# Adding the causal diagonal mask on VectorE in the score banks, in place of TensorE's mask products

**Profile.** One profiled execution on the slowest core, in us unless ns is written; L12 is line 12 of the kernel. 1 busy time (PEld: TensorE's weight loads), 2 busy tenths in 40 slices (PEclk: granted clock), 3 DMA queues, 4 the chain that ended last, 5 costly groups with the idle time before them and its releaser, 6 DMA issues.

```text
span 2952.9 us, 70309 instructions
## 1 busy us (share of the span) xinstructions
PE 2550.9 (86%) x27016; PEld 2025.4 (69%) x27016; DVE 1888.0 (64%) x3236; ACT 1765.8 (60%) x4949; POOL 1178.3 (40%) x732
## 2 busy tenths in 40 slices
PE   4888888888859998999989998999878888888885
PEld 3676766676647776777767776777667676676764
DVE  5667666666556665666656665666567676666663
ACT  3676777767635554555545554555466767776773
POOL 6877767676430000000010000000198776766761
PEclk7999999999979999999999999999999999999998
DMA  4111111111010000000000000000011111111111
GB/s 119 30 30 29 28 30 27 34 27 30 20 41 9 7 4 6 12 8 7 1 13 8 7 4 13 9 7 4 1 25 29 30 26 30 27 33 29 28 30 34
DMA packets 81798, 65.28 MB, mean 22 GB/s; under 512 B 38983, under 2 KB 64371, under 8 KB 81523
## 3 DMA queue, kind: packets, MB, share of 16 engines
q1 hardware_dynamic: 81523, 61.57, 8.6%
HBM read 10.17 MB, written 2.10 MB: 4 GB/s over the span
## 4 chain that ended last, share of the span: by engine, by line
PE 58%; ACT 14%; issue 12%; DVE 12%; DMA 1%; SPq 1%; POOL 0%; DVEq 0%; POOLq 0%; ACTq 0%
PE ps_z L893 8%; PE ps_qk L860 7%; ACT probs L492 6%; PE ps_v L879 4%; PE ps_z L289 4%; PE ps_z L339 3%; PE ps_w L918 3%; PE ps_s L316 3%; PE ps_w L909 2%; PE ps_qk L245 2%; DVE ca_nmax L1214 2%; PE ps_w L923 2%; PE ps_t L879 2%; PE ps_v L245 2%; DVE t L648 2%
## 5 line engine op out<-in xcount | busy, mean ns | idle before, releaser
L492 ACT ACTIVATE probs<-ps_s,nmax 128x128 f32<-128x128 f32 x1024 | 359.8, 380 | 112.7 <-DVE nmax L671 112.0
L768 POOL TENSOR_TENSOR rn<-ss,minus_half 128x16 f32<-128x16 f32 x128 | 373.6, 2918 | 67.9 <-DVE ss L660 63.4
L762 POOL TENSOR_TENSOR t<-t 128x1024 f32<-128x1024 f32 x128 | 303.3, 2370 | 173.6 <-DVE t L648 173.6
L1053 ACT COPY ca_pt<-ps_t 128x128 f32<-128x128 f32 (+3 forms) x384 | 163.2, 425 | 332.0 <-PE ps_t L879 331.8
L893 PE MATMUL ps_z<-ca_pt,va 128*64 128x128 f32 x4608 | 307.2, 278 | 0.0
L860 PE MATMUL ps_qk<-qm 64*128 64x512 f32 (+2 forms) x1152 | 278.1, 367 | 5.8 <-ACT ca_p L1077 5.8
L860 PE MATMUL ps_s<-qm 64*128 64x512 f32 (+2 forms) x1152 | 277.9, 367 | 0.0
L893 PEld LDWEIGHTS ps_z<-ca_pt,va 128*64 128x64 f32 x4608 | 246.3, 136 | 42.2 <-issue 37.5
L1303 POOL TENSOR_SCALAR xn<-x,ca_mv,ca_rstd 128x128 f32<-128x128 f32 x32 | 24.9, 793 | 619.4 <-PE ps_qk L934 619.3
L1077 ACT ACTIVATE ca_p<-ps_qk,ca_nmax 128x128 f32<-128x128 f32 (+7 forms) x256 | 189.9, 742 | 114.4 <-DVE ca_nmax L1214 111.5
L1171 DVE COPY ca_pt<-ps_v 128x512 f32<-128x512 f32 (+3 forms) x384 | 236.8, 617 | 31.9 <-PE ps_v L879 29.4
(11 more groups left out here) (194 smaller groups left out, 6946.8 us busy)
## 6 DMA issues: line engine op xcount, KB each, us to landing
v_mix<-v_cur SPq DMA_DIRECT2D x248, 128.0 KB, 2.3
m_cur<-m_sb SPq DMA_DIRECT2D x32, 256.0 KB, 2.5
h<-y SPq DMA_DIRECT2D x32, 128.0 KB
h<-y SPq DMA_DIRECT2D x32, 127.0 KB
result<-x SPq DMA_DIRECT2D x4, 512.0 KB, 4.2
x<-in_x_in SPq DMA_DIRECT2D x4, 448.0 KB, 7.0
cos_t<-in_rot_cos SPq DMA_DIRECT2D x2, 512.0 KB, 5.6
sin_t<-in_rot_sin SPq DMA_DIRECT2D x2, 512.0 KB, 6.0
```

The lines of the kernel that those rows point to most:

```text
L492: e = sc.activation(probs[:, h, :], ps_s[:, P * h:P * h + P], ACT.Exp, bias=nmax[:, v % 2, h:h + 1], accum_out=rsum[:, v % 2, h:h + 1])
L762: g.tensor_tensor(t1[:, s % 2, :, :, :], t1[:, s % 2, :, :, :], t2[:, :, :, :], ALU.add)\
L768: g.tensor_tensor(rn[:, :], ss[:, :], minus_half[:, :], ALU.pow).then_inc(S["powered"], 1)
L1053: sc.copy(ca_pt[:, i % 2, h, GROUP * g:k1, :], ps_t[:, 0:P * (k1 - GROUP * g)])\
```

**Timings so far.**

| what | value |
|---|---|
| time, median of 3 runs | 2954.12 us (2951.55 to 2954.7) |
| the profiled execution's own time / its span | 2954.9 us / 2952.9 us |
| causal stage, 860 to 2125 us | 1265 us |
| busy in it: TensorE / VectorE / ScalarE | 1192.74 / 823.73 / 660.20 us |
| mask products at L867 | 1024 matmuls, first at 867.5 us, last at 2114.8 us |
| granted TensorE clock in the causal stage | 0.98 |

**Reference program.**

```python
scores = jnp.einsum('bqhc,bshc->bhqs', q, k) / jnp.sqrt(d_head)
causal_mask = jnp.triu(jnp.ones((seq, seq), dtype=bool), k=1)
scores = jnp.where(causal_mask, MASK_FILL, scores)
probs = jax.nn.softmax(scores, axis=-1)
z = jnp.einsum('bhqs,bshc->bqhc', probs, v)
out = jnp.einsum('bqhc,chd->bqd', z, W_out) + b_out
```

**Patch.** The mask is kept as one 128 x 128 fp32 tile instead of two bf16 halves, and the bf16 half identities go. The last score product of a head now raises `ca_s`. VectorE adds the mask to the last 128 keys of both heads of the row in PSUM, and then takes both maxima.

```diff
-                            pe.matmul((ps_qk, ps_s)[h][:, at + c0:at + c1], ...
-                for half in range(2):
-                    for h in range(2):
-                        r = slice(W * h, W * h + W)
-                        mm = pe.matmul((ps_qk, ps_s)[h][:, at + P * i:at + P * i + P], half_ident[r, half, :],
-                                       cmask[r, half, :], start=False, stop=(half == 1), skip_group_check=True)
-                        if half:
-                            mm.then_inc(S["ca_s"], 1)
+                            mm = pe.matmul((ps_qk, ps_s)[h][:, at + c0:at + c1],
+                                           qm[r, par, 0, part_q, P * i:P * i + P], qm[r, par, 1, part_k, c0:c1],
+                                           start=(m == 0), stop=(m == len(PARTS) - 1), skip_group_check=True)
+                            if m == len(PARTS) - 1 and c0 + BANK >= keys:
+                                mm.then_inc(S["ca_s"], 1)
...
+            def mask(n, i, h):
+                dve.wait_ge(S["ca_s"], UNITS * n + 2 * i + h + 1)
+                diagonal = (ps_qk, ps_s)[h][:, score_bank(i) + P * i:score_bank(i) + P * i + P]
+                v.tensor_tensor(diagonal, diagonal, cmask[:, :], ALU.add).then_inc(S["ca_masked"], 1)
+
             def row_max(n, par, i, h):
-                dve.wait_ge(S["ca_s"], UNITS * n + 2 * i + h + 1)
+                if h == 0:
+                    mask(n, i, 0)
+                    mask(n, i, 1)
+                dve.wait_ge(S["ca_masked"], UNITS * n + 2 * i + h + 1)
                 at, keys = score_bank(i), (i + 1) * P
                 v.tensor_reduce(ca_nmax[:, par, i, h:h + 1], (ps_qk, ps_s)[h][:, at:at + keys],
                                 AX.X, ALU.max, negate=True).then_inc(S["ca_max"], 1)
```

More of the change, by code:

```diff
@@ L79, in build_program @@
         lmask = sb("lmask", [P, 3, P], BF16)
-        cmask = sb("cmask", [P, 2, P], BF16)
-        half_ident = sb("half_ident", [P, 2, P], BF16)
+        cmask = sb("cmask", [P, P])
         minus_half = sb("minus_half", [P, 2 * HEADS])
@@ L181, in build_program @@
             ca_turned ca_xn_hi ca_xn_lo ca_xn_t ca_proj ca_q_hi ca_q_ready ca_v_ready
-            ca_s ca_max ca_exp ca_pt ca_pt_dve ca_pt_act ca_pv
+            ca_s ca_masked ca_max ca_exp ca_pt ca_pt_dve ca_pt_act ca_pv
             ca_inverted ca_rinv_ready ca_r_made ca_rt_ready ca_z_ready ca_o ca_x_added""".split()
@@ L193, in build_program @@
         FIRST = 16 * 7
-        CONSTS = 16 * (14 + 2 + 3 + 2 + HC)
+        CONSTS = 16 * (11 + 2 + 3 + 2 + HC)
         NU = NT * B
@@ L554, in make_masks @@
             v.tensor_copy(ident_bf[:, :], ident[:, :])
-            v.tensor_copy(cmask[:, :, :], probs[:, 3:5, :])
-            v.tensor_copy(half_ident[:, :, :], probs[:, 5:7, :])
             v.tensor_copy(lmask[:, :, :], probs[:, 0:3, :]).then_inc(masks_ready, 1)
@@ L1319, in load_rest @@
             rest = [*((probs[W * r:W * r + W, c:c + n, :], src) for r in range(2) for c, n, src in
-                      ((0, 2, local_mask[0:W, :, :]), (2, 1, local_mask[W:P, 1:2, :]),
-                       (3, 2, causal_mask.rearrange("(s p) n -> p s n", p=W)),
-                       (5, 2, identity.rearrange("(s p) n -> p s n", p=W)))),
+                      ((0, 2, local_mask[0:W, :, :]), (2, 1, local_mask[W:P, 1:2, :]))),
+                    (cmask[:, :], causal_mask),
                     (wo_sb[:, :, :, :], wo.rearrange("l (j k) n -> k l j n", k=P)),
```

**Effect.** Slower: a run takes 0.61% more time than it did.

The changed kernel takes 2970.14 us (median of 5 runs, 2968.41 to 2978.92) where the kernel before took 2954.12 us in the same series: a ratio of 1.0061, 95% interval 1.0048 to 1.0075. It is slower by about 0.6%, 16 us.

What follows compares the result with a forecast made beforehand. The prediction took VectorE's instruction order in rows 3 to 5 as the limit, despite TensorE's high busy time. Row gains and losses summed to about +0.7 us a pair, +22 us over 32 pairs: 2975 us, range 2946 to 3000.

Steps and rivals of the forecast that it cites:

- the mechanism in rows 3 to 5: Causal stage: VectorE's instruction order, not its busy share, is the limit; additions before the maxima lose about 0.4 us a row.
- An addition costs about 0.2 us of VectorE's time: Between scores and maximum: 288 ns per addition, overlapping neighbours by about 0.09 us, so 0.42 us a row for two.
- Four mask products hold TensorE for 0.21 us a row: TensorE, causal stage: removing a row's mask products saves 0.21 us, at most 54 us over 256 rows.
- Rows 3, 4 and 5 lose about 0.4 us each: Causal stage: VectorE's chain sets these rows' pace, so the additions lengthen each by about 0.4 us.
- Rows 0 to 2 keep 0.4 to 0.5 us of the saving: Causal stage: these rows have slack on VectorE and keep some 0.4 to 0.5 us of TensorE's saving.
- Rows 6 and 7 come out even: Causal stage: in these two rows the saving on TensorE and the additions' delay about cancel.
- The sum of 0.7 us a pair: Causal stage: the rows' gains and losses net to about +0.7 us a pair, +22 us over 32 pairs.
- The way to the other side: More VectorE slack, only rows 4 and 5 lose: near 2930 us; chance of faster by over 0.2% was 0.22.

**Why the prediction was right in direction and close in size.**

The main cause, stated outright: the kernel became slower because in rows 3, 4 and 5 of each head pair (row i: 128 queries against (i + 1) x 128 keys) the order of VectorE's instructions is on the path, and the change put two additions into that order, ahead of the row's maxima; TensorE's saving there comes back almost only in row 4. With only these three rows masked by VectorE the kernel took 2986.21 us against 2956.64; with only the other five rows masked by VectorE it took 2938.76. The whole change is the sum of a loss and a gain: kernels with and without each of the two show that the additions cost 44 to 45 us of the causal stage, that the removed products gave back 26 to 27, and that the two hardly depend on each other (1.3 us).

The points of the prediction, one by one. Row times are means over the inner pairs, the 24 of 32 that are neither first nor last of a batch:

- It forecast 2975 us, within 2946 to 3000, and slower; 2970.14 us was measured. The direction held, and so did the mechanism in rows 3 to 5.
- An addition costs about 0.2 us of VectorE's time, 0.42 us a row. Measured: the maximum starts 0.40 us after the first addition (median of all 256 rows). This held.
- Four mask products hold TensorE for 0.21 us a row, 54 us at most in all. As the price of the products this was too high: it is the distance from the first mask product to the transposes behind it. Without the products, the transposes did not move up to where the mask products had stood. From the last score product to the first transposes it took 0.45, 0.39 and 0.34 us before and 0.32, 0.27 and 0.21 after (medians, for 512, 384 and 256 columns): 0.13 us saved, the rest is a gap that stays. With the mask left out altogether the causal stage became 26.8 us shorter, half of 54.
- Rows 3, 4 and 5 lose about 0.4 us each, 1.2 together. Measured: 0.49, 0.22 and 0.44, 1.15 together. Row 4 lost less: there the maximum before started just when the mask products ended and VectorE had finished the remainder of the next pair's queries, so taking the products away did help it. Its first maximum, counted from the row's first score product, moved from 1.48 to 1.76 us (medians), by 0.28 and not by 0.4.
- Rows 0 to 2 keep 0.4 to 0.5 us of the saving. Measured: 0.44 (0.31 for rows 0 and 1, 0.13 for row 2). This held in the inner pairs; in the first pair of a batch row 1 lost 0.46 us (1.41 to 1.87).
- Rows 6 and 7 come out even. This failed: each kept its 0.13 us. With the additions only in rows 0 to 2, 6 and 7, these two rows took as long as with no mask at all, to 0.02 us: VectorE has more slack there than the delay takes.
- Terms that were left out: the causal stage began 4 us sooner, of which the earlier first cast of the start-up accounts for 2.75; and the first pair of each batch lost 1.17 us, over twice as much as an inner pair.
- The sum of 0.7 us a pair was 0.46 in the inner pairs, which over 32 pairs would be 15 us where 22 were forecast. The first pairs and the ends of the batches brought the growth of the causal stage to 18.2 us, and the start-up took 4 of them back. That the total came within 5 us of the forecast is therefore partly luck: the saving that rows 6 and 7 kept was missed, and so were a further loss and the head start.

The way to the other side that the prediction named, only rows 4 and 5 lose and most of the saving stays, asked for slack in row 3 that is not there: row 3 lost the most of all, 0.49 us.

The Trainium skill, in "Perfetto Trace Analysis", section "Optimization Strategies", advises, when the matmul engine is idle waiting for others, to "optimize those engines that are blocking the critical path to keep the matmul engine going". The trace agrees with that advice: before the change TensorE was busy for 1193 of the 1265 us from 860 to 2125 us, the highest of all engines, and yet with all mask work gone rows 3 to 5 became only 0.13 us shorter of 15.28, with TensorE's wait for VectorE's copies up from 20.9 to 25.1 us in the middle of the stage.

**What to carry to other kernels.**

A stage's busiest engine need not set the pace in each of its parts. Before work is moved from it to another engine, go through the rows or steps of one period, and ask in each which engine's order releases the next step; here the same move gained about 0.13 us in each of five rows and cost 0.2 to 0.5 us in each of three, and moving it in the five alone gave 0.5% where moving it in all lost 0.6%. Price what is removed by where the next instruction will start without it, not by where the removed ones stood.

**What was not expected of the hardware.**

Between the last score product and the first transposes behind it there is a gap that the mask products had partly filled. The score products, which run in pairs with one for each head, start 0.23, 0.17 and 0.12 us after the pair before (512, 384 and 256 columns), but the first transposes come 0.32, 0.27 and 0.21 us after the last pair, about 0.09 later than another pair of score products would. Four mask products in between, 0.21 us from the first of them to the transposes, lengthened the way by only 0.13 us. What makes the gap was not tried and stays open.

The additions write into the score tiles in PSUM that they read, and that showed no price of its own: 289 to 299 ns (medians) against 288 (mean) for the addition that reads one PSUM tile and writes SBUF, with the maxima behind them as long as before (median 746 ns against 758 and 747).
